# Softmax row sums: accumulated with the exponentials, or reduced from them afterwards

## The edit

ScalarE's eight exponentials of a tile no longer carry an accumulator output. VectorE waits for the exponentials, reduces the stored 128x8x128 probabilities along the last axis into `esum` (a new semaphore orders it ahead of the reciprocal), and goes on as before. The wait that guarded reuse of `esum` moves from ScalarE to VectorE.

```diff
+        s_es = sem("s_es")
...
                 act.wait_ge(s_mx, t + 1)
                 if t:
                     act.wait_ge(s_p1, t)
-                if t > 1:
-                    act.wait_ge(s_rs, t - 1)
                 for r in range(2):
                     for j in range(4):
                         last = act.activation(prob[:, r, j, :], SC[r][:, j * P:(j + 1) * P], ACT.Exp,
-                                              bias=mx[:, 4 * r + j:4 * r + j + 1],
-                                              accum_out=esum[:, t % 2, 4 * r + j:4 * r + j + 1])
+                                              bias=mx[:, 4 * r + j:4 * r + j + 1])
                 last.then_inc(s_exp, 1)
...
                 dve.wait_ge(s_exp, t + 1)
                 if t:
                     dve.wait_ge(s_pn, t)
+                if t > 1:
+                    dve.wait_ge(s_rs, t - 1)
+                dve.tensor_reduce(esum[:, t % 2, :], prob.rearrange("p r j c -> p (r j) c"), AX.X,
+                                  ALU.add).then_inc(s_es, 1)
+                dve.wait_ge(s_es, t + 1)
                 dve.reciprocal(rsum[:, :], esum[:, t % 2, :]).then_inc(s_rs, 1)
```

## The program it belongs to

```python
sim = jnp.einsum('bhwid,bhwjd->bhwij', bq, bk)
sim = jnp.where(mask, -jnp.finfo(sim.dtype).max, sim)
attn = jax.nn.softmax(sim, axis=-1)
out = jnp.einsum('bhwij,bhwjd->bhwid', attn, bv)
...
x = x + o @ wo
...
h = a * jax.nn.gelu(g, approximate=False)
x = x + h @ w2 + b2
```

## Where the time went without the edit

| | before |
|---|---|
| device time, median of 3 runs | 989.72 us (982.99 to 994.65) |
| the profiled execution's own time | 983.0 us |
| its span | 981.2 us |
| PE (TensorE matmuls) busy | 869.9 us (89%) |
| DVE (VectorE) busy | 653.3 us (67%) |
| ACT (ScalarE) busy | 587.4 us (60%) |
| POOL (GpSimd) busy | 579.8 us (59%) |
| mean granted TensorE clock | 0.949 |

### One profiled run, no edit

The page is one execution under the profiler, slowest core; times in us unless marked ns, Lnnn a source line. Parts: engine busy times, 40 slices in busy tenths (PEclk is TensorE's granted clock), DMA queues, the critical chain, the costliest instruction groups (busy, mean ns, idle before and its releaser), DMA issues. The chain is left out here.

```text
span 981.2 us, 21337 instructions
## 1 busy us (share of the span) xinstructions
PE 869.9 (89%) x8064; PEld 573.9 (58%) x8064; DVE 653.3 (67%) x1198; ACT 587.4 (60%) x1739; POOL 579.8 (59%) x262
## 2 busy tenths in 40 slices
PE   4899999999999985899686877899999999999876
PEld 2576665666666663456664754566666665666652
DVE  3787697787878762498295135776867686686631
ACT  1478777877778772423310113787777777867741
POOL 4988675857667630289930006887667675856600
PEclk9899999999999998779797897999999999999997
DMA  5234211110211010000069931121211111110101
GB/s 189 51 98 141 66 40 28 44 44 23 48 30 34 23 33 12 0 1 1 12 182 284 240 132 33 45 55 23 49 28 45 33 44 32 35 34 23 45 1 53
DMA packets 55114, 57.32 MB, mean 58 GB/s; under 512 B 4667, under 2 KB 40037, under 8 KB 54757
## 3 DMA queue, kind: packets, MB, share of 16 engines
q1 hardware_dynamic: 55012, 55.96, 21.6%
HBM read 27.37 MB, written 3.41 MB: 31 GB/s over the span
## 5 line engine op out<-in xcount | busy, mean ns | idle before, releaser
L872 POOL TENSOR_TENSOR arena<-arena 128x1024 f32<-128x1024 f32 x64 | 151.2, 2362 | 159.3 <-DVE arena L747 158.4
L879 POOL TENSOR_TENSOR rn<-smax,exp_half 128x16 f32<-128x16 f32 x64 | 187.4, 2928 | 16.2 <-DVE smax L786 12.9
L690 ACT ACTIVATE arena<-bank,mx 128x128 f32<-128x128 f32 x512 | 181.0, 400 | 1.8 <-DVE mx L756 1.7
L655 ACT ACTIVATE arena<-bank 128x512 f32<-128x512 f32 x128 | 77.0, 602 | 152.2 <-DVE arena L747 152.0
L354 POOL TENSOR_TENSOR rstd<-vare,exp_half 128x4 f32<-128x4 f32 x28 | 29.5, 1052 | 189.4 <-DVE vare L348 189.4
L887 POOL TENSOR_TENSOR arena<-arena,rn 128x1024 f32<-128x1024 f32 x64 | 125.7, 1963 | 5.0
L690 ACT ACTIVATION_READ_ACCUMULATOR arena<-bank,mx 128x1 f32 x512 | 123.1, 240 | 0.0
L768 DVE TENSOR_TENSOR arena<-arena,rsum 128x512 f32<-128x512 f32 x128 | 98.2, 808 | 2.2
L574 PE MATMUL bank<-arena,w 128*128 128x512 f32 (+1 forms) x192 | 93.4, 626 | 4.1 <-ACT arena L679 2.5
L756 DVE TENSOR_REDUCE mx<-bank 128x4 f32<-128x512 f32 x128 | 82.1, 682 | 20.3 <-PE bank L471 18.8
L745 DVE TENSOR_TENSOR arena<-bank,arena 128x512 f32<-128x512 f32 x128 | 87.3, 682 | 10.0 <-PE bank L415 8.8
(11 more groups left out here) (163 smaller groups left out, 1771.6 us busy)
## 6 DMA issues: line engine op xcount, KB each, us to landing
vmix<-v SPq DMA_DIRECT2D x128, 128.0 KB, 2.4
arena<-kpad SPq DMA_DIRECT2D x32, 512.0 KB, 7.2
arena<-xa SPq DMA_DIRECT2D x32, 128.0 KB, 2.4
arena<-xb SPq DMA_DIRECT2D x32, 128.0 KB, 2.3
arena<-in_wqkv SPq DMA_DIRECT2D x4, 768.0 KB, 7.3
rotd<-arena SPq DMA_DIRECT2D x1, 2048.0 KB, 8.6
arena<-rotd SPq DMA_DIRECT2D x1, 2048.0 KB, 7.7
x_main<-in_x SPq DMA_DIRECT2D x4, 256.0 KB, 3.9
```

What stands on the lines that cost most here:

```text
L655: act.activation(sq[t % 2][:, at:at + INNER], bk[:, :], ACT.Square).then_inc(s_to, 1)
L690: last = act.activation(prob[:, r, j, :], SC[r][:, j * P:(j + 1) * P], ACT.Exp, bias=mx[:, 4 * r + j:4 * r + j + 1], accum_out=esum[:, t % ...
L872: pool.tensor_tensor(t1[t % 2], t1[t % 2], t2[t % 2], ALU.add).then_inc(s_add, 1)
L879: pool.tensor_tensor(rn[:, :], smax[:, t % 2, :], exp_half[:, :], ALU.pow).then_inc(s_rn, 1)
```

## A guess before measuring

TensorE, 97% busy from 700 to 900 us, was taken to have little slack against the VectorE and ScalarE ring feeding it; 10 us in plain steps plus 11 us in gelu steps gave about 20 us: 1009 us, range 992 to 1030.

## Measured

The edit cost 6.5% of the run time.

| | before | after |
|---|---|---|
| device time, median of 4 runs | 990.66 us (982.99 to 994.65) | 1052.51 us (1050.08 to 1056.85) |
| ratio to before, 95% interval | | 1.0654 (1.0609 to 1.0698) |
| span of the profiled execution | 981.2 us | 1049.4 us |
| DVE busy | 653.3 us | 754.0 us |
| ACT busy | 587.4 us | 546.9 us |

The change costs 62 us, three times the forecast. The ratio and its interval are not taken from the two medians, whose quotient is 1.0624.

A forecast was written before the change was run, and what follows sets the result against it.

The forecast's parts named there:

- The scaling would escape GpSimd: VectorE's scaling, 1.3 us later, avoids GpSimd's multiply, 0.35 us a tile back; about 980 us; faster by over 1%: chance 0.07.
- Gelu steps, 11 us: In 16 gelu steps the square waiting for the rotation gets the whole 1.3 us; perhaps 0.7 us reaches TensorE: 11 us.
- Plain steps, about 10 us: In 48 or so plain steps exponentials' earlier end returns most of 1.3 us; rotation moves say 0.2 us: 10 us.
- ScalarE and VectorE form the ring: In the attention halves the DVE and ACT ring feeds TensorE with little slack; delaying the rotation soon delays TensorE.

## Afterwards

### Why the prediction was wrong

It forecast slower by 2%, 1009 us with 1030 us as the upper bound; the kernel took 1052.5 us. The main cause of the outcome is a collision: the reduction moved VectorE's scaling of the probabilities under GpSimd's multiply by the inverse norms. A wait on GpSimd that starts the multiply only when the scaling is over took 48.5 us off the changed kernel and only 11.5 us off the kernel before, so the collision is about 37 of the 62 us.

- **The scaling would escape GpSimd (the step that failed).** The prediction saw that the scaling ran slower beside the multiply before the change, but considered only that a shift of 1.3 us takes it out of the way, and entered that as the way to the faster side; in its sum the collision stood at nothing, without a reason. (Its 650 ns for an undisturbed scaling instruction is too low: the shortest record is 677 ns, the median 689 ns.) The scaling moved in. Before, 12 of the 64 pairs of scaling instructions were stretched, mostly to 2.56 us from 1.29 us; after, 31 were, 16 of them to about 3.0 us. In one plain step of the changed kernel the scaling starts at 897.81 us and the multiply at 898.21 us; the second instruction of the pair starts at 898.42 us, lasts 2.39 us instead of 0.69 us and ends 0.55 us after the multiply. In all 31 pairs the stretched scaling instruction started after the multiply had started, and ended 0.54 to 0.55 us after it was over. The Trainium skill, "SBUF — State Buffer", sections "Who interferes with whom" and "Summary: rules for kernel authors", says that a VectorE instruction with two SBUF inputs contends with a GpSimd instruction that reads SBUF, and that the second of the two to issue is blocked in full until the first is over. The trace agrees for the multiply, which reads 128x1024, by those 31 pairs. It does not agree for the inverse norms, which read 128x16: in the kernel before 52 scaling instructions lay wholly inside their 2.9 us, and each took 0.68 to 0.69 us. The reduction, with one input, took 1.21 to 1.22 us in the 14 cases in which it ran beside the multiply, as it did elsewhere.
- **Nothing was entered for the delay beyond the stall itself.** The collision stretched the scaling by 38.9 us in the changed kernel (121.7 less 82.8) and cost 48.5 us; in the kernel before it stretched it by 15.4 us (98.2 less 82.8) and cost 11.5 us. A stall thus cost more in the kernel with the reduction, which fits a ring whose slack the reduction had used up. In the plain step above, TensorE waited 1.69 us, its granted clock then was 0.50 from 906 to 908 us, and an output projection took 2.04 us where that of the kernel with the multiply held took 1.14 us in its like step. With the multiply held the clock stayed at 1.00 from 700 to 900 us, against 0.97, and TensorE was busy for 872.4 us with the same matmuls, against 891.0 us. That the clock makes up the rest is what the traces suggest; no run separated it.
- **Gelu steps, 11 us: the mechanism was right, the size too small.** In the 16 steps that also run the feed-forward gates on VectorE, the reduction stands behind the gates, where it finds no idle time. The prediction took 0.7 of the 1.3 us as reaching TensorE; moving the reduction ahead of the gates gave back 19.3 us with the multiply held and 21.9 us without. The reduction with the semaphore turn behind it is 1.24 us, and 14 of the 16 gelu steps have a tile waiting behind the gates, so all of it, 17 us, reached the time, within the noise.
- **Plain steps, about 10 us: near.** With the multiply held and the reduction ahead of the gates, 6.2 us remain over the kernel before with the same wait. The exponentials' saving was 0.7 us a tile (they start every 0.25 us, and had started every 0.34 us), a little under the 0.8 to 1.2 us that was taken. It was needed: with the accumulator reads put back beside the reduction the kernel took 1099.5 us.
- **ScalarE and VectorE form the ring: right.** TensorE's second probability transposes, held behind the copy of the values and so behind the rotation, waited for that copy 7.2 us before and 51.1 us in the changed kernel; it was 25.3 us with the multiply held, and 9.8 us with the reduction ahead of the gates as well.

The three shares, 37 us of collision, 19.3 us in the gelu steps and 6.2 us left over, come to 62.5 us by the way they are taken, as each is a difference of the same times; what supports them is that the move ahead of the gates was worth about as much with and without the collision.

### What to carry to other kernels

Before work is moved onto VectorE, look at what GpSimd runs in the 2 to 3 us behind the place, and not only at whether the total time fits: here two instructions with two SBUF inputs each shifted under a GpSimd multiply that reads SBUF, and their time more than doubled. Such a collision is known by instructions of one shape with two durations (a pair of 1.29 and of 3.00 us here), and one wait on the engine that has slack can keep them apart. An added instruction belongs where its engine idles with the input ready: here ahead of the gates, which by itself gave back a third of the loss.

### What the runs showed of the hardware

- One more wait on GpSimd, which was busy for 59% of the span, made the kernel before faster as well: 978.5 us, against 990.0 us (ratio 0.9890).
- Not every GpSimd instruction that reads SBUF held up the scaling: beside the multiply over 128x1024 a pair took up to 3.00 us, beside the inverse norms over 128x16 it took 1.29 us.
- The accumulator read shows 240 ns, but removing it brought the exponentials of 128x128 only 0.09 us closer to each other.
- In the step looked at, the lower granted clock came after TensorE's wait and not in it: 1.00 while TensorE was busy for 0.53 of 2 us, then 0.50 from 906 to 908 us, when it was busy throughout.
